# Attention with a mixture of experts: the transposes of the head sums put directly behind the transposes of the probabilities

**Profiler page.** The page is one execution under the profiler, slowest core; times in us unless marked ns, Lnnn a source line. Parts: engine busy times, 40 slices in busy tenths (PEclk is TensorE's granted clock), DMA queues, the critical chain, the costliest instruction groups (busy, mean ns, idle before and its releaser), DMA issues.

```text
span 528.0 us, 11205 instructions
## 1 busy us (share of the span) xinstructions
PE 507.8 (96%) x3332; PEld 403.9 (76%) x3332; DVE 417.3 (79%) x987; ACT 337.3 (64%) x630; POOL 349.7 (66%) x349
## 2 busy tenths in 40 slices
PE   7989999999999999999999999989899999999995
PEld 4757778878877887887788777777688787788884
DVE  5699789789879888887888788965888776775764
ACT  3657667566666666675666667764667666766553
POOL 3646657576576656665764764816888778778884
PEclk9999999999999999999999999999999999999999
DMA  8041011010110110110100002004225144253251
GB/s 269 19 163 34 7 42 31 11 40 1 39 40 0 40 40 0 40 40 0 40 10 29 30 27 101 1 2 161 82 83 161 61 143 128 75 160 101 84 181 40
DMA packets 21005, 33.74 MB, mean 64 GB/s; under 512 B 3891, under 2 KB 8051, under 8 KB 20851
## 3 DMA queue, kind: packets, MB, share of 16 engines
q1 hardware_dynamic: 20080, 31.84, 19.5%
q10 hardware_dynamic: 898, 1.58, 0.9%
HBM read 31.04 MB, written 2.36 MB: 63 GB/s over the span
## 4 chain that ended last, share of the span: by engine, by line
PE 63%; POOL 12%; issue 9%; DVE 8%; ACT 5%; DMA 1%; ACTq 1%; POOLq 0%; DVEq 0%; SPq 0%
PE bank L486 12%; PE bank L488 12%; PE bank L487 12%; PE bank L531 11%; POOL keys L448 9%; PE bank L551 9%; PE bank L540 6%; DVE r_lo L991 3%; POOL r_lo L453 2%; DVE keys L1271 1%; ACT r_hi L797 1%; ACT probs L797 1%; DMA keys<-in_wq 1%; PE bank L575 1%; ACT probs L863 1%
## 5 line engine op out<-in xcount | busy, mean ns | idle before, releaser
L991 DVE TENSOR_TENSOR r_lo<-bank,r_hi 128x512 fp32r<-128x512 f32 (+1 forms) x135 | 84.4, 684 | 39.6 <-ACT r_hi L797 37.2
L385 POOL TENSOR_TENSOR probs<-probs,inv 128x512 f32<-128x512 f32 x63 | 64.9, 1050 | 73.1 <-DVE inv L1081 73.1
L448 POOL TENSOR_TENSOR keys<-keys 128x512 f32<-128x512 f32 x64 | 88.3, 1386 | 29.4 <-DVE keys L1271 27.2
L797 ACT ACTIVATE r_hi<-bank 128x512 fp32r<-128x512 f32 (+1 forms) x135 | 70.0, 603 | 52.3 <-PE bank L551 52.3
L377 POOL TENSOR_TENSOR probs<-probs,row_max 128x512 f32<-128x512 f32 x60 | 62.6, 1044 | 39.1 <-DVE row_max L1069 39.1
L486 PE MATMUL bank<-ct_hi,m_hi 128*128 128x256 f32 x256 | 76.0, 297 | 2.3 <-DVE m_lo L991 1.7
L797 ACT ACTIVATE keys<-bank 128x512 f32<-128x512 f32 x128 | 72.7, 590 | 8.3 <-PE bank L488 6.6
L486 PE MATMUL bank<-r_hi,b_hi 128*128 128x256 f32 x256 | 72.9, 285 | 0.1
L487 PE MATMUL bank<-r_hi,b_lo 128*128 128x256 f32 x256 | 72.4, 283 | 0.0
L488 PE MATMUL bank<-r_lo,b_hi 128*128 128x256 f32 x256 | 72.3, 283 | 0.0
L488 PE MATMUL bank<-ct_lo,m_hi 128*128 128x256 f32 x256 | 72.2, 282 | 0.0
(11 more groups left out here) (148 smaller groups left out, 1230.5 us busy)
## 6 DMA issues: line engine op xcount, KB each, us to landing
keys<-routes SPq DMA_DIRECT2D x128, 128.0 KB, 2.9
craw<-in_ctx SPq DMA_DIRECT2D x32, 128.0 KB, 2.8
ctr<-in_ctx_t SPq DMA_DIRECT2D x16, 128.0 KB, 2.2
xt<-in_x_t SPq DMA_DIRECT2D x16, 128.0 KB, 2.3
out_x<-craw SPq DMA_DIRECT2D x8, 256.0 KB, 2.9
xall<-in_x SPq DMA_DIRECT2D x1, 1536.0 KB, 7.2
keys<-in_w_gate SPq DMA_DIRECT2D x1, 576.0 KB, 3.5
keys<-in_wq SPq DMA_DIRECT2D x2, 256.0 KB, 4.0
```

Of the source, the lines that this page charges most:

```text
L385: nc.gpsimd.tensor_tensor(part, part, inv[:, 8 * half:8 * half + 8].unsqueeze(2).to_broadcast([P, 8, SEQ]), ALU.mult).then_inc(probs_made, 1)
L448: nc.gpsimd.tensor_tensor(at, at, ring[:, n, :], ALU.mult).then_inc(scaled, 1)
L797: copy = lambda dst, src: nc.scalar.activation(dst, src, ACT.Copy)
L991: sub = lambda dst, a, b: nc.vector.tensor_tensor(dst, a, b, ALU.subtract)
```

**Old kernel.**

| what | value |
|---|---|
| median time | 529.51 us |
| profiled execution, its own time | 529.75 us |
| span of the profile | 528.0 us |
| TensorE matmul busy | 507.8 us (96%), granted clock full throughout |
| VectorE busy | 417.3 us (79%) |
| ScalarE busy | 337.3 us (64%) |
| GpSimd busy | 349.7 us (66%) |
| TensorE's share of the chain that ended last | 63% |

**Reference program.**

```python
def xattn(query, key, value, positional_mask, Wq, Wk, Wv, Wo, bo):   # 16 heads of 64, width 128
    q, k, v = (query @ Wq.T), (key @ Wk.T), (value @ Wv.T)           # split into heads
    weights = einsum('bqhd,bkhd->bhqk', q, k) * scale + mask + causal
    out = einsum('bhqk,bkhd->bqhd', softmax(weights), v)
    return out.reshape(batch, seq, -1) @ Wo.T + bo

x = x + xattn(layernorm(x), ctx, ctx, mask, Wq, Wk, Wv, Wo, bo)      # x, ctx: 64 x 64 x 128
x = x + moe(layernorm(x))                                            # 16 experts, top 2, one shared
```

**Patch.** The two transposes of the head sums, with the wait for the score bank ahead of them, stood between the second and the third key block. They now stand directly behind the transposes of the probabilities, ahead of the first key block. No instruction and no wait is added or removed.

```diff
@@ body(i, first, last) of TensorE
                     turn_probs(s % 2, 1)
+                    if r == 0 and not first:
+                        pe.wait_ge(masked, 2 * pair + 3)
+                        turn_attn(group - 2, score_bank[0])
 
                     new, j0 = (group + 1, 4) if r == 0 else (group + 2, 0)
 ...
                         turn_attn(GROUPS - 2, acc[:, GT:2 * GT])
-                    if r == 0 and not first:
-                        pe.wait_ge(masked, 2 * pair + 3)
-                        turn_attn(group - 2, score_bank[0])
                     if more_keys:
```

**Estimate beforehand.** TensorE was taken to set the pace, any wait there being added to the end. About 0.5 us a group (0.41 + 0.1 + 0.2 - 0.22) at 14 places gave 7.0 us, so 536.5 us, range 534.0 to 538.8.

**After the run.** Slower: a run takes 1.3% more time than it did.

The changed kernel takes 536.12 us (median of six runs, 535.78 to 538.13) against 529.72 us for the kernel before (median of six runs): 6.4 us or 1.28% slower, ratio 1.0128, 95% interval 1.0109 to 1.0147. The profiled execution took 535.78 us with a span of 534.1 us, and the granted clock was full in both profiles, so the clock has no part in it.

The account below looks back on a forecast made before the run.

Parts of the forecast that it names:

- TensorE sets the pace there, and nothing is caught up: At the key blocks TensorE is busy 96% of the span; a late TensorE makes the mask late, so every group waits.
- The sum of one group: Transposes of the head sums at the new place: 0.41 + 0.1 + 0.2 - 0.22, about 0.5 us lost per group.
- 0.41 us for the missing mask: New place: TensorE ready at 129.54, VectorE's mask of the lower score half ends at 129.95, 0.41 us too late.
- 0.22 given back at the old place: Behind two key blocks: taking the transposes out gives back 0.14 + 0.08 = 0.22 us.
- The lower case: All 14 places without the latencies: 14 x 0.33 = 4.6 us slower.
- The last group: Last of the 14 places: logits stood ahead of the transposes and cover as much, so it pays about the same.
- The way to the other side: New place: TensorE arrives later than modelled, mask done, only 14 x 0.08 us saved, 528.4 us; faster had chance 0.04.
- a saving of 0.08 us a group at the old place: Second product of the key block behind the transposes comes after 0.20 us where 0.12 is usual.

**Why the prediction was right.**

**The main cause.** The changed kernel is 6.4 us slower because TensorE, 14 times, stands at the transposes of the head sums until VectorE has emptied the score bank (in 13 of them with its mask, in the last with the subtraction of the row maxima). Counted from the start of the transposes of the probabilities, TensorE was ready at 0.85 us, the mask ended at 1.26 us, and the head sums started at 1.31 to 1.32 us in seven of 13 groups and at 1.39 us in six. Moving that wait alone, with the transposes left in their old place, took 537.51 us against 529.68 us. Leaving the transposes in the new place and ending the mask 0.6 us earlier in 13 of the 14 groups took 530.61 us. So the wait is the cost; the place itself cost 0.17 us over the 13 groups (267.83 against 267.66 us with the early mask in both).

**That TensorE sets the pace there, and nothing is caught up**, was forecast and held. VectorE's mask follows its r_lo operations (the low parts of the results), which hang on TensorE's products of the pair before. So the mask ended 1.25 to 1.26 us behind the start of the transposes in all 13 groups of both kernels, however late TensorE already was. The time from the first of these places to the last grew from 267.65 us to 273.85 us, 0.48 us for each of 13 groups.

**The sum of one group** was put at 0.41 us for the missing mask, 0.1 for the semaphore and the first weight load, 0.2 for the two transposes, less 0.22 given back at the old place. Measured on the average of the 13 groups: 0.41, 0.09, 0.19 and 0.22, which is 0.47 us. The 0.1 was an estimate with no measurement behind it, and its closeness is partly luck: the single groups have 0.06 us or 0.13 us. The forecast was 0.49 us, rounded to 0.5, so 7.0 us for 14 groups. Measured in the trace were 6.20 us for 13 and 0.45 for the last, 6.65 us. The stages ahead of these groups and behind them were some 0.6 us shorter in the traced execution, so the spans of the profiles differ by 6.1 us; the medians differ by 6.4. The forecast time was 536.5 us, the measured one 536.12.

**The lower case was added up wrongly.** Without the latency the prediction gave 0.33 us a group and 4.6 us in all. Its own terms, 0.41 + 0.2 - 0.22, give 0.39 us, or 5.5 us. That is still less than the 6.4 us measured; the forecast itself does not use the figure.

**The last group** was said to pay about the same, since the logits ahead of its transposes covered the wait. It paid 0.45 us (1.92 to 2.37 us from the transposes of the probabilities to the first product over the heads).

**The way to the other side** was that the modelled starts run ahead of the real ones, so that TensorE finds the mask done. It did not happen: TensorE waited in all 14 groups. The 528.4 us named for that way could not have come out either. They rested on a saving of 0.08 us a group at the old place, read as the price of a change from transposes to products. The kernel with the mask made earlier does find the bank free, and its pair took 10.45 us with the transposes in the new place and 10.44 us in the old one. The 0.08 us come back in the new place: the head sums start 0.93 us behind the transposes of the probabilities, where the first key product started at 0.85. Since transposes follow transposes there, it is not a change of kind, and what takes these 0.08 us is open.

The Trainium skill, "TensorE: Matmul & The Clock Gate", section "The mechanism", has it that matmuls start and end strictly in program order, only weight loads being pulled ahead. The trace agrees as to the order: with the wait for the mask moved alone, the key products, which have no use for the mask, stood behind that wait until 0.13 us after the mask's end.

**What to carry to other kernels.**

Before moving an operation up on the engine that sets the pace, compare two moments counted from the same event: when that engine is ready at the new place, and when the last thing it needs there is ready. Here the old place had 1.1 us of slack (2.36 against 1.26 us) and the new one lacked 0.41 us. One key block, 0.80 us, between the two sets of transposes was enough to cover it: the kernel with the head sums behind the first key block took 530.02 us. Here VectorE's mask came as late as TensorE did, so the shortfall was paid in every group. Either side had a remedy: the mask one VectorE operation earlier (530.61 us), or the waiting transposes one key block later.

**What the runs showed of the hardware.**

The waits of TensorE understate this kind of wait. For the changed kernel the view has

```profile
PE bank L567 <- DVE probs L1061: 3.3, 13, 0.3
```

and for the kernel with the wait alone moved

```profile
PE bank L486 <- DVE probs L1062: 3.9, 13, 0.3
```

but the same 13 groups cost 6.20 us and 7.3 us (66.45 to 341.44 us there, against 267.65). In the traced group of the changed kernel the view counts from the modelled end of the eight transposes (129.96 + 1.10 = 131.06) to 131.28, so 0.22 us. Yet with no wait the next instruction starts 0.85 us behind their start, at 130.81, ahead of that end. So the loss is read here from starts to starts. The Trainium skill, "Perfetto Trace Analysis", section "Tensor Engine Instruction (MATMUL, LD_WEIGHTS)", says that TensorE's end times are estimated from the size of the instruction and not observed. The trace agrees in so far as neighbouring matmuls overlap by these ends: a key product at 131.47 us ends at 131.83, and the next one starts at 131.68.

The time from the end of VectorE's mask to the first TensorE instruction behind the wait is not one number. With the fp32 transposes of the head sums there, it was 0.13 to 0.14 us in six groups and 0.05 to 0.06 us in seven. With fp32r key products there, it was 0.16 to 0.17 us in the same six, 0.12 to 0.13 us in six of the seven, and 0.06 us in the last of them. So it differs with the group as well as with what waits, and no run here shows why.
